# Long convolution: where the norm's sums over partitions stand, who loads the grid, who forms the pixel sums

**Trace summary.** The page is one execution under the profiler, slowest core; times in us unless marked ns, Lnnn a source line. Parts: engine busy times, 40 slices in busy tenths (PEclk is TensorE's granted clock), DMA queues, the critical chain, the costliest instruction groups (busy, mean ns, idle before and its releaser), DMA issues. The chain is left out here.

```text
span 6110.4 us, 72884 instructions
## 1 busy us (share of the span) xinstructions
PE 5081.1 (83%) x22486; PEld 2628.5 (43%) x22486; DVE 4908.9 (80%) x6708; ACT 3384.9 (55%) x4253; POOL 4779.0 (78%) x2219
## 2 busy tenths in 40 slices
PE   6888888888888888888888887972549989889897
PEld 2333333333433433433333334420326656566565
DVE  7999999999999999999999996006467677776665
ACT  4555565566566566555555552000437767667776
POOL 5999999999999999999999994000337767667676
PEclk8999999999999999999999998885879999999999
DMA  4555556555555555555555552681449999999999
GB/s 178 203 201 207 195 201 207 198 196 208 195 200 204 203 197 205 198 200 204 203 198 202 203 195 71 286 322 19 92 105 177 188 169 188 182 170 189 187 189 209
DMA packets 1424095, 1152.36 MB, mean 189 GB/s; under 512 B 1216728, under 2 KB 1226096, under 8 KB 1415792
## 3 DMA queue, kind: packets, MB, share of 16 engines
q1 hardware_dynamic: 1421330, 1149.30, 65.9%
q10 hardware_dynamic: 2528, 0.26, 0.0%
HBM read 814.23 MB, written 21.09 MB: 137 GB/s over the span
## 5 line engine op out<-in xcount | busy, mean ns | idle before, releaser
L871 POOL TENSOR_TENSOR mamba_state<-mamba_state,mamba_c_row 128x1024 f32<-128x1024 f32 x1024 | 2410.7, 2371 | 70.6 <-DVE mamba_state L831 62.5
L1750 POOL TENSOR_TENSOR l3s_el<-l3s_s_sb,l3s_eh 128x1024 f16<-128x1024 f32 (+2 forms) x584 | 1169.8, 2014 | 1121.0 <-ACT l3s_s_sb L1735 1113.5
L705 PE MATMUL mamba_y_ps<-mamba_state,ident 128*128 128x512 f32 x4096 | 1993.8, 613 | 40.6 <-POOL mamba_state L871 39.2
L831 DVE TENSOR_TENSOR_SCAN mamba_state<-mamba_decay,mamba_b_ps 128x1024 f32<-128x1024 f32 x704 | 1609.1, 2286 | 78.8 <-ACT mamba_b_ps L787 1.5
L705 PEld LDWEIGHTS mamba_y_ps<-mamba_state,ident 128*128 128x128 f32 x4096 | 780.4, 195 | 867.2 <-issue 681.1
L1758 DVE TENSOR_SCALAR_CACHE_REDUCE l3s_s_sb<-l3s_s_ps 128x512 f32<-128x512 f32 (+1 forms) x1096 | 753.5, 689 | 484.5 <-PE l3s_s_ps L1694 461.4
L1707 PE MATMUL l3s_o_ps<-l3s_vt,l3s_et 128*128 128x257 f16 x4368 | 878.3, 278 | 194.6 <-DMA l3s_et<-l3s_el 130.0
L1734 ACT ACTIVATE l3s_eh<-l3s_s_sb,l3s_shift 128x1024 f16<-128x1024 f32 (+2 forms) x584 | 634.5, 1087 | 541.8 <-DMA l3s_et<-l3s_el 441.3
L787 ACT ACTIVATE mamba_decay<-mamba_dt,mamba_A 128x1016 f32<-128x1016 f32 x704 | 791.7, 1133 | 235.5 <-POOL mamba_dt L852 167.0
L817 DVE TENSOR_TENSOR mamba_b_ps<-mamba_dtu,mamba_b_ps 128x1024 f32<-128x1024 f32 x704 | 850.8, 1209 | 30.8 <-PE mamba_b_ps L693 30.7
L693 PE MATMUL mamba_b_ps<-mamba_bc,mamba_pick 128*128 128x512 f32 x1408 | 571.9, 488 | 288.9 <-DVE mamba_state L831 282.2
(11 more groups left out here) (301 smaller groups left out, 5216.0 us busy)
## 6 DMA issues: line engine op xcount, KB each, us to landing
mamba_c_row<-mamba_c_rows SPq DMA_DIRECT2D x1024, 512.0 KB, 3.7
mamba_b_row<-mamba_c_rows SPq DMA_DIRECT2D x320, 512.0 KB, 4.8
l_ring_a<-in_L_conv_W SPq DMA_DIRECT2D x28, 1024.0 KB, 11.0
l2b_ring_b<-in_L_conv_W SPq DMA_DIRECT2D x26, 1024.0 KB, 11.1
mamba_xs<-X SPq DMA_DIRECT2D x64, 256.0 KB, 5.5
l_ring_a<-in_L_conv_W SPq DMA_DIRECT2D x14, 704.0 KB, 12.7
l2b_ring_b<-in_L_conv_W SPq DMA_DIRECT2D x13, 704.0 KB, 12.7
l_ring_a<-in_L_conv_W SPq DMA_DIRECT2D x14, 640.0 KB, 12.1
```

The costliest lines, as they stand in the source:

```text
L705: last = nc.tensor.matmul(y_ps[:, half(h)], C["ident"][:, :], state[:, s % STATES, half(h)], start=False, stop=(s == S - 1))
L831: nc.vector.tensor_tensor_scan(state[:, s % STATES, :], by, add, 0.0, ALU.mult, ALU.add).then_inc(s_scan, 1)
L871: nc.gpsimd.tensor_tensor(state[:, s % STATES, :], state[:, s % STATES, :], c_row[:, s % C_ROWS, :], ALU.mult).then_inc(s_hc, 1)
L1750: nc.gpsimd.tensor_tensor(el[:, part, off:off + EXPW], s_sb[:, par, j * EXPW:(j + 1) * EXPW], eh[:, part, off:off + EXPW], ALU.subtract).t ...
```

**Starting point.**

| what | value |
|---|---|
| median of 3 runs | 6102.17 us (6101.44 to 6105.2) |
| profiled execution: own time, span | 6112.24 us, 6110.4 us |
| second scan ends, `top_blocks` begins | 3718.3 us, 3723.0 us of the span |
| products with W1 and W2 on TensorE | 3861.7 to 4094.8 us |
| bn_stats of the second norm (VectorE, x128) | 4169.2 to 4194.0 us |
| last row of its scale and bias | 4201.1 us |
| averages end, attention begins | 4232.1 us, 4232.6 us |
| GpSimd, 128x1024 f32 addition-like op of the scans (L871), mean | 2371 ns |
| VectorE, bn_stats beside a GpSimd copy, and alone (x128) | 24.81 us, 24.80 us |
| granted clock 3758 to 3770, 3770 to 3778, 3820 to 3858 us | 1.00, 0.73, 0.50 |
| transfers of the grid, 4104 to 4149 us | 5070 packets, 2.56 MB, 44.9% of 16 engines |

**Reference program.**

```python
# layer 2, on _gn(x): 16 blocks (4 x 4) of 16 x 16 pixels, for each of 64 sequences of the kernel's layout
scores = einsum('gbcl,gc->gbl', xb, conv_w)           # one score per pixel
p = softmax(scores)
_, idx = top_k(p, K)                                  # K = 25 of L = 256 pixels
st = mask - p + p                                     # straight-through mask
gath = take_along_axis(st * xb, sort(idx))            # the chosen pixels, in order
feat = concatenate([gath, st])                        # K * 128 + 256 = 3456 values
h = relu(feat @ W1 + b1)                              # W1: 3456 x 3456
rec = h @ W2 + b2                                     # W2: 3456 x 3328, 13 maps of 16 x 16
x = x + einsum('bohw,co->bchw', grid_of(rec), out_w)
# layer 3, on _gn(x)
for scale in (4, 2, 1):                               # 4: averages of 4 x 4 pixels, 2: of 2 x 2
    out += resize(attention(avg_pool(x, scale)))
x = x + out
```

**Patch.** In `top_blocks` the two sums over partitions move into the accumulation of the scores, behind r = 47 and r = 55; ScalarE copies two turned pairs instead of 16 before the square root and the exponential; TensorE turns pairs 2 to 19 before the choice's transposes and 20 to 31 after them. The biases share one tile of two rows, b2 being loaded among the weight tiles. `grid` lives in the block of the products, and is loaded by the sync queue (8 maps a term) and ScalarE's queue (5 maps a term), each transfer waiting for its own part of `rec_dram`. `average` holds the second norm, and GpSimd forms the sums of 2 and of 4 pixels.

```diff
-EARLY = 16
+EARLY, MEAN_AT, VAR_AT = 20, 47, 55
...
# scalar
-                    for i in range(EARLY):
-                        copy(i)
+                    copy(0)
+                    copy(1)
                     gn.scalar(act)
                     act.preload_act_table_set(EXP_LN_TABLES)
                     act.wait_ge(s_normed, 1)
                     nc.scalar.activation(ex[:, :], moved, ACT.Exp, accum_out=total[:, 0:1]).then_inc(s_exp, 1)
-                    for i in range(EARLY, ROWS // 2):
+                    for i in range(2, ROWS // 2):
                         copy(i)
...
# tensor
+                        if r == MEAN_AT:
+                            gn.tensor_mean(pe)
+                        if r == VAR_AT:
+                            gn.tensor_var(pe)
                     last.then_inc(s_score, 1)
                     for i in range(2, EARLY):
                         turn(i)
-                    gn.tensor_mean(pe)
-                    gn.tensor_var(pe)
-                    for i in range(EARLY, ROWS // 2):
-                        turn(i)
                     pe.wait_ge(s_pick, 2)
...
                     last.then_inc(s_turn, 1)
+                    for i in range(EARLY, ROWS // 2):
+                        turn(i)
...
# block b: one bias tile, grid, load_grid
-            b1 = b_.sb("b1", [1, HID])
-            b2 = b_.sb("b2", [1, OUT])
+            bias = b_.sb("bias", [ROWS + 1, WCOLS])
+            grid = b_.sb("grid", [TERMS * OC, ROWS * L], bf16)
-            rec_left = b_.sb("rec_left", [P, WCOLS])
+            rec_left = hidden
...
+            def load_bias(sp, vector, width):
+                row = vector.rearrange("(o n) -> o n", o=1)
+                for c, n in ((0, WCOLS), (1, width - WCOLS)):
+                    sp.dma_start(bias[c * ROWS:c * ROWS + 1, 0:n], row[:, c * WCOLS:c * WCOLS + n]).then_inc(s_bias, 16)
+
+            def load_grid(eng, c):
+                n = (WCOLS // L, OC - WCOLS // L)[c]
+                for term, (copy, _) in enumerate(PAIRS_OF_PARTS):
+                    first = term * OC + c * (WCOLS // L)
+                    eng.wait_ge(s_kept[copy], 2 * 16)
+                    eng.dma_start(grid[first:first + n, :].rearrange("o (r l) -> o r l", l=L),
+                                  rec_dram[copy, c, :, 0:n * L].rearrange("r (o l) -> o r l", l=L)).then_inc(s_grid, 16)
...
# sync
+                    load_bias(sp, W["b1"], HID)
                     for i in range(WSLOTS, len(tiles)):
                         load_tile(sp, i)
+                        if i == 4 * WSLOTS:
+                            load_bias(sp, W["b2"], OUT)
...
-                    sp.wait_ge(s_kept, 6 * 16)
+                    load_grid(sp, 0)
# tensor, per span of the product
-                            nc.tensor.matmul(acc[i][lanes[c], 0:n], one, bias[:, at:at + n], start=True, stop=False)
+                            row = slice(c * ROWS, c * ROWS + 1)
+                            nc.tensor.matmul(acc[i][lanes[c], 0:n], C["one"][row, 0:ROWS],
+                                             bias[row, i * BANK:i * BANK + n], start=True, stop=False)
# scalar, behind the middle part
+                    load_grid(act, 1)
...
# average
+            @block.gpsimd
+            def _(pool):
+                for b in range(B):
+                    xv = X[:, b * PIX:(b + 1) * PIX].rearrange("p (q e) -> p q e", e=2)
+                    rows = pair[:, b % 2, :].rearrange("p (y e g) -> p y e g", e=2, g=G)
+                    wait(pool, s_quad, b - 1)
+                    nc.gpsimd.tensor_tensor(pair[:, b % 2, :], xv[:, :, 0], xv[:, :, 1], ALU.add).then_inc(s_pair, 1)
+                    pool.wait_ge(s_pair, b + 1)
+                    nc.gpsimd.tensor_tensor(pooled[2][:, b, :].rearrange("p (y g) -> p y g", g=G),
+                                            rows[:, :, 0, :], rows[:, :, 1, :], ALU.add).then_inc(s_quad, 1)
...
             @block.vector
             def _(dve):
+                gn.vector(dve)
...
-                    step(nc.vector.tensor_tensor(pair[:, :], xv[:, :, 0], xv[:, :, 1], ALU.add))
-                    step(nc.vector.tensor_tensor(qv, rows[:, :, 0, :], rows[:, :, 1, :], ALU.add))
+                    dve.wait_ge(s_quad, b + 1)
                     step(nc.vector.scalar_tensor_tensor(qv, qv, 0.25, per(scale_g), ALU.mult, ALU.mult))
...
-        group_norm_stats(nc, sem, "l3g", X, C, scale_g, bias_g)
```

More of the change, by code:

```diff
@@ L1338, in top_blocks, with out_ps @@
             hidden_t = b_.sb("hidden_t", [P, KT, ROWS])
-            b1 = b_.sb("b1", [1, HID])
-            b2 = b_.sb("b2", [1, OUT])
+            bias = b_.sb("bias", [ROWS + 1, WCOLS])
+            grid = b_.sb("grid", [TERMS * OC, ROWS * L], bf16)
             rec = [b_.sb(f"rec{k}", [P, WCOLS], bf16) for k in range(3)]
-            rec_left = b_.sb("rec_left", [P, WCOLS])
+            rec_left = hidden
             acc = [b_.ps(f"acc{i}", [P, BANK]) for i in range(4)]
             turn_ps = [b_.ps(f"hidden_ps{i}", [P, 4, 2, ROWS]) for i in range(4)]
+            def out_ps(i):
+                return acc[i % 8][:, :] if i % 8 < 4 else turn_ps[i % 8 - 4][:, :, :, :].rearrange("p a c r -> p (a c r)")
             s_bias = sem(f"{tag}_bias_loaded")
@@ L1352, in top_blocks @@
             s_low = sem(f"{tag}_rec_low")
-            s_kept = sem(f"{tag}_rec_written")
+            s_kept = [sem(f"{tag}_rec_written_{k}") for k in range(3)]
+            s_grid = sem(f"{tag}_grid_loaded")
+            s_o = sem(f"{tag}_out_product")
+            s_add = sem(f"{tag}_x_updated")
+            def load_bias(sp, vector, width):
[9 more added lines that the diff above has]
+                                  rec_dram[copy, c, :, 0:n * L].rearrange("r (o l) -> o r l", l=L)).then_inc(s_grid, 16)
             def pieces(width):
@@ L1370, in _ @@
                 def _(sp):
-                    sp.dma_start(b1[:, :], W["b1"].rearrange("(o n) -> o n", o=1)).then_inc(s_bias, 16)
-                    sp.dma_start(b2[:, :], W["b2"].rearrange("(o n) -> o n", o=1)).then_inc(s_bias, 16)
+                    load_bias(sp, W["b1"], HID)
                     for i in range(WSLOTS, len(tiles)):
                         load_tile(sp, i)
+                        if i == 4 * WSLOTS:
+                            load_bias(sp, W["b2"], OUT)
                     for part, ready in ((0, s_high), (1, s_mid), (2, s_low)):
@@ L1378, in _, with product @@
                             sp.dma_start(rec_dram[part, c, :, 0:width],
-                                         rec[part][c * ROWS:(c + 1) * ROWS, 0:width]).then_inc(s_kept, 16)
-                    sp.wait_ge(s_kept, 6 * 16)
+                                         rec[part][c * ROWS:(c + 1) * ROWS, 0:width]).then_inc(s_kept[part], 16)
+                    load_grid(sp, 0)
                 @block.tensor
                 def _(pe):
-                    def product(first, lhs, bias, width):
-                        one = C["one"][0:1, 0:ROWS]
+                    def product(first, lhs, width):
                         lanes = [slice(c * ROWS, (c + 1) * ROWS) for c in range(2)]
@@ L1402, in _ @@
                     pe.wait_ge(s_bias, 32)
-                    product(0, lambda k: feat[:, k, :], b1, HID)
+                    product(0, lambda k: feat[:, k, :], HID)
                     ready = {j: max(x for x, (i, lo, hi, n) in enumerate(pieces(HID)) if i * BANK + lo < (j + 1) * P
@@ L1414, in _ @@
                     pe.wait_ge(s_htc, 7)
-                    product(2 * KT, lambda k: hidden_t[:, k, :], b2, OUT)
+                    pe.wait_ge(s_bias, 64)
+                    product(2 * KT, lambda k: hidden_t[:, k, :], OUT)
+                    pe.wait_ge(s_grid, 2 * TERMS * 16)
+                    pe.wait_ge(s_left, len(pieces(OUT)))
+                    for i in range(ROWS // 2):
+                        wait(pe, s_add, i - 7)
+                        nc.tensor.matmul(out_ps(i), out_wt[:, :], grid[:, i * BANK:(i + 1) * BANK],
+                                         start=True, stop=True).then_inc(s_o, 1)
                 @block.scalar
@@ L1442, in _ @@
                     for x, (i, lo, hi, n) in enumerate(pieces(OUT)):
+                        dve.wait_ge(s_ht, 4)
                         dve.wait_ge(s_high, max(y for y, piece in enumerate(pieces(OUT)) if piece[0] == i) + 1)
@@ L1452, in _ @@
                                                 ALU.subtract).then_inc(s_low, 1)
[L1454 to L1478, removed]
                     Xv = X[:, :].rearrange("p (n h w) -> p n h w", n=B, h=N)
@@ L1485, in _ @@
                         nc.vector.tensor_tensor(
-                            at, at, acc[i % 8][:, :].rearrange("p (n h w) -> p n h w", n=2, h=SIDE), ALU.add).then_inc(s_add, 1)
+                            at, at, out_ps(i).rearrange("p (n h w) -> p n h w", n=2, h=SIDE), ALU.add).then_inc(s_add, 1)
 SHIFT_UP = 10.0
@@ L1500, in attend @@
         result = {k: pm.sb(f"out{k}", [P, B, size[k]]) for k in (2, 4)}
```

(40 more changed lines are left out.)

**Effect.**

| | before | changed |
|---|---|---|
| median of 20 runs | 6101.14 us (6093.23 to 6106.75) | 6091.59 us (6081.4 to 6102.4) |
| profiled execution: own time, span | 6112.24 us, 6110.4 us | 6089.91 us, 6088.1 us |

A forecast was written before the change was run, and what follows sets the result against it. From 3723 to 4233 us stages follow without overlap, so savings add: scores and choice 6 + grid 17 + averages 14.5 = 37.5 us off 6102.2, giving 6065 us, range 6053 to 6080; scans and full attention untouched.

The forecast's parts named there:

- The grid: Loading of the grid, 4104.3 to 4148.7 us: two queues end in about 27 us and begin 2 to 3 earlier; 17 us off.
- the other case: Grid loading: if both queues land on the same few engines, the saving is only 4 us; no chance given.
- the floor of 20 us: Grid loading: engines are busy for 44.9% of the stretch with 12 transfers, so 20 us is the least it could take.
- The full attention: Stage behind the changed stretch: claimed untouched, like the scans, with no saving or cost counted for it.
- The averages: Norm and averages: GpSimd takes 14 us from VectorE, about 7.1 us an image hidden behind the norm; 14.5 us saved.
- Scores and choice: Block's start to first picker operation: mean, variance and choice 14 us earlier, but the picker waits for all pairs; 6 us saved.
- such a case: Scores and choice: if the clock halves for part of the pair turning, the saving is 2 us instead of 6.
- Bias and weights: Bias load and its matmuls, within the weight stream: counted as zero.
- The strongest way to slower: GpSimd's reads slow VectorE's statistics by half (12 us), queues gain nothing, bias loads stall weights: about 6115 us; slower has chance 0.02.

**Why the prediction was wrong.**

Forecast were 37.5 us, measured 9.6 us. The main cause is that the second queue did not speed up the loading of the grid: 2.7 us came of a forecast 17. The second is that about 10 us of what was saved ahead of the full attention, whose code is unchanged, did not reach the end of the kernel. The rest is small.

**The grid: wrong, 14.3 us.** The prediction reckoned that 12 transfers issued by one queue in 35.5 us, with DMA engines busy for 44.9% of the time, would end in about 27 us when two queues share them, and took off 17 us. It named the other case, both queues on the same few engines, gave it 4 us, and passed it over. That case came. From first issue to first product it took 44.4 us before (46.3 us in a second profile of the same kernel) and 45.8 us with two queues; with all twelve back on one queue it took 46.3 us. The failed step is the reading of 35.5 us of issue as the queue's own time: with the other six moved to ScalarE's queue, the six that were left took 35.5 us as well, which fits a queue held back by engines that had not finished. With it failed the floor of 20 us, which counted on all 16 engines. A share of 45% was a few full engines, not sixteen half idle ones: the share was 0.33 during transfers of 5 rows, 0.62 during transfers of 8, 0.96 during transfers of 13, and 0.53 with one of 8 and one of 5 in flight at once. With the same 4992 pieces in six transfers of 13 rows, on one queue, it took 34.2 us at a DMA share of 0.87, and the kernel's median was 6075.2 us, 25 us under the kernel before. (That kernel's copy in DRAM was laid out otherwise too, but a piece took longer in it, a median of 100 ns against 51 ns, so the gain is not quicker pieces.) What was gained, 2.7 us, is the earlier start: the first issue came 4 us sooner after the first split, where 2 to 3 us had been forecast, and the loading itself was not shorter.

The Trainium skill, "DMA: Bandwidth & Descriptors", section "Issuing engines are not separate DMA queues", says that transfers of different issuing engines run on the same 16 DMA engines and that a second one saves only the time to issue. Here it agrees: 45.8 against 46.3 us.

**The full attention: not foreseen, about 10 us.** The prediction said that this stage is untouched and added the savings. With the full attention left out of both kernels, the changed one is 19.2 us faster; with it, 9.6 us. That saved time comes off the end in full did not hold. The 9.6 us between the two are loose (about 2 to 17 us, redrawn from the runs' times), and the cut and the whole kernels were timed apart. In the profiles the full attention, a stage with a DMA share of 1.00, lasted 1614.7 and 1614.6 us in two of the kernel before, 1621.3 us in the changed one, 1625.9 us with six transfers of 13 rows (in a run 8.1 us above that kernel's median), 1615.7 us with twelve transfers on one queue and 1615.5 us with the averages alone. So 6.6 us of the loss stand in the full attention of the changed kernel's one profile. Not all of it need lie there: where the attention was not longer, the medians also fell by less than the stretch, by 14.3 of 18.8 us with twelve transfers on one queue and by 9.6 of 15.6 us with the averages alone, and the scans, with the same code, vary by more than that. The full attention is the likely place; the mechanism stays open. The use of ScalarE's queue for the grid is a suspect, as the kernel with twelve transfers on one queue was 5.3 us faster in spite of a stretch 4.3 us longer, but the kernel with six transfers of 13 rows, on one queue too, had the longest attention in its profile.

**The averages: right.** Forecast 14.5 us, measured in the profiles 14.4 us in the changed kernel and 14.8 us with this part alone, whose median fell by 9.6 us (4 to 15). GpSimd needed 5.95 us an image, not 7.1, and was done 8.7 us early; that price had been too high, without harm. The statistics on VectorE were not slowed (24.80 us in both).

**Scores and choice: right in kind, 4.7 us instead of 6.** Where the forecast put 22.4 us for 48 score products it was 23.0, and seven pairs took 0.9 us each and not 0.7, at a granted clock of 0.54 after 4.28 us of idleness; for such a case the prediction had allowed 2 us. VectorE's choice is no longer what ends last; the 32 pairs are.

**Bias and weights: counted as zero, 1.3 us faster in this profile.** The weight products scatter by 2.6 us between kernels with the same code for them, so this isn't told from nothing.

**The strongest way to slower** that the prediction named (GpSimd slowing the statistics, no gain from the queues, stalls of the weight stream) came true in its second part alone.

**What to carry to other kernels.**

Before a second queue is given to a group of transfers, look at how many rows each transfer's slowest dimension has: a DMA share near one half with long issues can be a few full engines (here 0.33, 0.62 and 0.96 with 5, 8 and 13 rows). Join or lay out the transfers so that more engines take part; here 13 rows instead of 8 and 5 cut the wait from 53.2 to 41.1 us on one queue. And when the last stage runs at the pace of saturated transfers, a saving ahead of it should be checked on the whole kernel: here 19.2 us without that stage were 9.6 us with it.

**What the runs showed that was not expected.**

- Thirteen engines at once are not 13/8 as fast as eight: a piece of 512 bytes took 82 ns an engine (six transfers of 13 rows, 31.5 us), where twelve transfers of 8 and 5 rows on one queue, with 768 pieces on the fullest engines, come to 57 ns (43.8 us).
- VectorE's operations with two inputs in SBUF on 64x256 took 0.42 us alone and 0.71 us beside a running GpSimd copy. The same operation of the choice, before (GpSimd's last copy had ended at 3787.7):

```profile
3788.02 0.42 DVE L1245 TENSOR_TENSOR l2a_keep<-l2a_mask,l2a_prob 64x256 f32<-64x256 f32 x1
```

  and in the changed kernel, with the copies still going on:

```profile
3764.70 8.11 POOL L1143 COPY l2a_offset<-X 128x512 f32<-128x512 f32 x11 [0.20 <-PE l2a_xt_ps L1286]
...
3768.82 0.71 DVE L1245 TENSOR_TENSOR l2a_keep<-l2a_mask,l2a_prob 64x256 f32<-64x256 f32 x1
```

  bn_stats, with one input, was not slowed by GpSimd's sums. The Trainium skill, "SBUF — State Buffer", section "Who interferes with whom", says that a VectorE operation with two inputs in SBUF contends with a GpSimd operation that reads SBUF, and one with at most one input, outside certain modes, does not; the section "SBUF: two separate sides" has the loser of the shared ports wait for the other's whole instruction; the rows agree that the two hold each other up, and bn_stats agrees that one input is free of it. That each waits for the other's whole length they don't show: one of each was done every 0.74 us, less than the 0.42 and 0.62 us that the two take alone. It cost nothing here, as VectorE waited 7.4 us afterwards.
- The scans alone, with the same code, last 3712.3 to 3723.0 us from one profile to the next: more than this change is worth.
